# One block for three stages: waits on single semaphores in place of two meetings of all engines, SBUF as one arena

## The diff under test

The three stages become functions that only emit each engine's instructions, and one block at the end calls the three in a row for every engine. An engine goes from one stage to the next without meeting the others; where it needs something of the stage before, it waits on that stage's semaphore. SBUF tensors that change hands lie at fixed places of one arena. Along with that, the stores of keys and queries send the low rows first and count low and high rows on semaphores of their own; the load of `mb_f` goes out ahead of the other loads of the second stage, and that of `x_f` behind them; the tanh of the gates moves from the end of the first stage's ScalarE program to its step of the third chunk of keys. The diff, without its changes of indentation:

```diff
+Stage = namedtuple("Stage", "sync gpsimd scalar vector tensor sems")
+def carve(arena, at, shape, dt):
+    size = prod(shape) * (4 if dt in (F32, I32) else 2)
+    view = arena[:, at // 2:(at + size) // 2]
+    if dt != F16:
+        view = view.bitcast(dt)
+    names = "abcd"[:len(shape)]
+    sizes = dict(zip(names, shape))
+    return view.rearrange(f"p ({' '.join(names)}) -> p {' '.join(names)}", **sizes)
+ARENA = 91136
+AT_STAGE = {1: 0, 0: 8192, 2: 16384}
+AT_W = {"k": 24576, "v": 32768, "q": 40960}
+AT_SPILL, AT_PAIR_H, AT_PAIR_L = 49152, 57344, 65536
+AT_OUT_H, AT_MASK, AT_ONES = 73728, 86016, 90112
+AT_PROBS = {(0, 0): AT_STAGE[1], (0, 1): AT_W["k"], (1, 0): AT_W["v"], (1, 1): AT_PAIR_H}
+AT_SUMS = (AT_PAIR_L, AT_OUT_H)
...
@@ project, stores @@
-                store(K, "K", 0, keys_stored[0])
+        store(K, "K", 0)
...
-                def store(out, kind, c, stored):
+        def store(out, kind, c):
                     sp.wait_ge(lo_done, LOS[number(kind, c, GROUPS - 1)] + 1)
                     hi, lo = out_h[:, hi_buffer(kind, c)], out_l[:, lo_buffer(kind, c)[0]]
-                    for at, src in zip((HI0, HI1, LO), (hi, hi, lo) if kind == "K" else (hi, lo, hi)):
+            low_at, high_at = (LO, (HI0, HI1)) if kind == "K" else (HI1, (HI0, LO))
+            def rows(at, src, stored):
                         for h in range(HG):
                             to = out[at:at + W, h, c] if kind == "K" else out[at:at + W, :, h, :]
-                            sp.dma_start(to, src[h * W:(h + 1) * W]).then_inc(stored, 16)
+                    sp.dma_start(to, src[h * W:(h + 1) * W]).then_inc(stored[f"{kind}{c}"], 16)
+            rows(low_at, lo, low_stored)
+            for at in high_at:
+                rows(at, hi, high_stored)
...
@@ project, end of SyncE's program @@
                 sp.dma_start(Q[ONE_ROW:ONE_ROW + 1, 0].rearrange("o h t -> o (h t)"), shift[:, 0, :]).then_inc(shift_loaded, 16)
-                sp.wait_ge(rows_stored, 16 * ROW_DMAS)
-                sp.wait_ge(queries_stored, 16 * STACK_DMAS)
-                for c in range(CC):
-                    sp.wait_ge(keys_stored[c], 16 * STACK_DMAS)
...
@@ project, ScalarE @@
                     if kind == "K" and c >= 2 and at == 0:
-                        act.wait_ge(keys_stored[c - 2], 16 * STACK_DMAS)
+                act.wait_ge(high_stored[f"K{c - 2}"], HIGHS)
...
                         if c == 3:
-                            act.wait_ge(keys_stored[2], 16 * STACK_DMAS)
-                            act.wait_ge(keys_stored[3], 16 * STACK_DMAS)
+                    act.wait_ge(low_stored["K2"], LOWS)
+                    act.wait_ge(low_stored["K3"], LOWS)
                         act.activation(V[:, c * ST + at, :], bank, ACT.Copy).then_inc(values_out, 1)
...
-                    if n in SPILL_STEPS:
-                        spill_hi_of(SPILL_STEPS.index(n))
+            if (kind, c, at) == ("K", 2, 0):
                 act.wait_ge(gates_loaded, 16 * 2)
                 act.activation(gate[:, 1, :], gate[:, 0, :], ACT.Tanh)
+            if n in SPILL_STEPS:
+                spill_hi_of(SPILL_STEPS.index(n))
...
@@ attend, SyncE @@
-                sp.dma_start(x_f[:], x.rearrange("(s p) d -> p s d", p=P)).then_inc(x_loaded, 16)
-                sp.dma_start(bv_f[:], bv.partition_broadcast(P)).then_inc(bv_loaded, 16)
                 sp.dma_start(mb_f[:], mb.rearrange("o (p c) -> (o p) c", p=P)).then_inc(mb_loaded, 16)
+        sp.wait_ge(before["rows_stored"], before["rows"])
+        sp.wait_ge(before["set_free"], HG * len(SETS))
+        for name in ("Q0", "K3"):
+            sp.wait_ge(before["high_stored"][name], before["highs"])
+        sp.dma_start(bv_f[:], bv.partition_broadcast(P)).then_inc(bv_loaded, 16)
                 for stored in spill_stored:
                     sp.wait_ge(stored, 16 * w_spilled.shape[0] // len(spill_stored))
+        sp.dma_start(x_f[:], x.rearrange("(s p) d -> p s d", p=P)).then_inc(x_loaded, 16)
...
@@ attend, GpSimd @@
+        pool.wait_ge(before["bank_filled"], before["steps"])
+        pool.wait_ge(before["set_free"], HG * len(SETS))
+        for name in ("K2", "K3"):
+            pool.wait_ge(before["high_stored"][name], before["highs"])
...
@@ attend, ScalarE @@
+        act.wait_ge(before["c3_split"], 2)
                 for u in range(UNITS):
...
+            if u == PAIRS:
+                for stored in spill_stored:
+                    act.wait_ge(stored, 16 * w_spilled.shape[0] // len(spill_stored))
...
                 act.wait_ge(den_done, QUADS + 1)
-                act.activation(den[:], banks[:, DEN_BANK, :], ACT.Copy)
+        act.activation(den[:], banks[:, DEN_BANK, :], ACT.Copy).then_inc(den_copied, 1)
...
@@ attend, VectorE @@
+        dve.wait_ge(before["rows_stored"], before["rows"])
                 dve.memset(selector[:], 0.0).then_inc(zeros_ready, 1)
...
@@ attend, TensorE @@
+        def stacked(name):
+            pe.wait_ge(before["high_stored"][name], before["highs"])
+            pe.wait_ge(before["low_stored"][name], before["lows"])
...
@@ attend, TensorE, slot(n) @@
+            elif n == 0:
+                pe.wait_ge(before["values_out"], JT)
+                pe.wait_ge(before["set_free"], HG * (len(SETS) - 1) + 1)
+                stacked("K3")
...
@@ attend, TensorE, scores(u, q) @@
+            if n == 0:
+                pe.wait_ge(before["rows_stored"], before["rows"])
+                stacked("Q0")
+            if g == 0 and q == 0 and j % ST == 0:
+                stacked(f"K{j // ST}")
                     if p == 0 and q == 0:
                         pe.wait_ge(shift_loaded, 16 * (g + 1))
+            if n < SCORE_RING:
+                pe.wait_ge(before["values_out"], JT - ST + n + 1)
...
@@ attend, TensorE, values(u, jj) @@
+            if u == 0 and jj == 0:
+                pe.wait_ge(before["values_out"], JT)
+                pe.wait_ge(before["set_free"], HG * len(SETS))
...
@@ ffn @@
+        sp.wait_ge(before["den_done"], before["sums"] - 2)
                 sp.dma_start(b2_f[:], b2.partition_broadcast(P)).then_inc(b2_loaded, 16)
...
+        pool.wait_ge(before["pv_done"], before["values"] - 3)
+        pool.wait_ge(before["sum_copied"], GROUPS)
                 pool.memset(lr_l[:], 1.0).then_inc(zeros_ready, 1)
...
                         controller(0)
+                pe.wait_ge(before["w_loaded"], 16 * 8)
                         first()
...
+        pe.wait_ge(before["den_copied"], 1)
+        pe.wait_ge(before["o_copied"], GROUPS)
                 turn_den(0)
                 turn_heads(0)
...
@@ build, one block in place of three; sync, gpsimd, scalar and vector alike @@
+        with nc.Block() as block:
+            @block.tensor
+            def _(pe):
+                projected.tensor(pe)
+                attended.tensor(pe)
+                fed.tensor(pe)
```

More of the change, by code:

```diff
@@ L9 @@
+from collections import namedtuple
 from contextlib import ExitStack
+from math import prod
 import concourse.bass as bass
@@ new lines, in project @@
+    stats = sb("stats", [P, ST, 6], F32)
+    moments = sb("moments", [P, 3, ST], F32)
+    small = sb("small", [P, 5, ST], F32)
+    loaded = [[sem(f"loaded{i}{h}") for h in range(2)] for i in range(STAGES)]
+    consts_loaded = sem("consts_loaded")
+    gates_loaded = sem("gates_loaded")
+    ident_zero = sem("ident_zero")
+    ident_ready = sem("ident_ready")
+    pads_ready = sem("pads_ready")
+    ones_ready = sem("ones_ready")
+    bias_ready = sem("bias_ready")
+    spread_loaded = sem("spread_loaded")
@@ new lines, in project @@
+    spread_ready = sem("spread_ready")
+    split_hi = sem("split_hi")
+    split_lo = {n: sem(f"split_lo_{n}") for n in SPLITS}
+    ln_step = sem("ln_step")
+    sqrt_done = sem("sqrt_done")
+    bank_filled = sem("bank_filled")
+    hi_done = sem("hi_done")
+    lo_done = sem("lo_done")
+    values_out = sem("values_out")
+    set_filled = sem("set_filled")
+    set_free = sem("set_free")
+    turn_filled = sem("turn_filled")
+    turn_left = sem("turn_left")
+    neg_max_ready = sem("neg_max_ready")
@@ new lines, in split_to, with hi_buffer, lo_buffer, bank_of @@
+    def split_to(name, pairs, w):
+        return pairs[:, PAIR[name]] if name[0] == "c" else w[name]
+    def hi_buffer(kind, c):
+        return 2 if kind == "Q" else c % 2
+    def lo_buffer(kind, c):
+        turn = ["K0", "Q0", "K1", "K2", "K3"].index(f"{kind}{c}")
+        return turn % 2, [None, None, low_stored["K0"], low_stored["Q0"], low_stored["K1"]][turn]
+    def bank_of(n):
+        return banks[:, RING + n % RING if STEPS[n][0] == "T" else n % RING, :]
+    def sets_of(c):
+        return [i for i, item in enumerate(SETS) if item[0] == c]
@@ L672, in attend @@
+    return Stage(sync, gpsimd, scalar, vector, tensor, {
+        "bank_filled": bank_filled, "steps": len(STEPS), "values_out": values_out, "set_free": set_free,
```

(191 more changed lines are left out.)

1752 lines of the change are left out of this document (769 added, 983 removed).

## The computation

```python
def reference(x, ctx, mask, g_xattn, g_ffn, Wq, bq, Wk, bk, Wv, bv, m1, m2, mb, w1, w2, b2):
    x = x + tanh(g_xattn[0]) * attention(layernorm(x), ctx, ctx, mask, Wq, bq, Wk, bk, Wv, bv)
    x = x + tanh(g_ffn[0]) * ffn(layernorm(x), m1, m2, mb, w1, w2, b2)
    return x

def attention(x_q, x_k, x_v, mask, ...):
    q, k, v = heads(x_q @ Wq.T + bq), heads(x_k @ Wk.T + bk), heads(x_v @ Wv.T + bv)
    scores = einsum('bhqw,bhkw->bhqk', q, k) / sqrt(32) - 10000.0 * (1.0 - mask)
    return merge(einsum('bhqk,bhkw->bhqw', softmax(scores), v))

def ffn(x, m1, m2, mb, w1, w2, b2):
    quant_mask = argmax(einsum('bl,lxy->bxy', x @ m1, m2) + mb, axis=-1)   # 32 groups of 64
    relu = max(einsum('ai,aji->aj', x, w1p[j, quant_mask]), 0)
    return einsum('ai,aij->aj', relu, w2p[j, quant_mask]) + b2
```

## Where the time went without the edit

| | |
|---|---|
| time, median of 3 runs | 455.24 us (454.01 to 456.9) |
| profiled execution | 453.42 us; span of its slowest core 451.6 us |
| spans of the 8 cores | 443.3 to 451.6 us |
| PE busy | 406.1 us (90%) |
| DVE busy | 348.6 us (77%) |
| POOL busy | 245.9 us (54%) |
| ACT busy | 212.1 us (47%) |
| median from issue to landing, spilled weights stored by GpSimd (w_spilled<-spill_pair) | 8.7 us |
| median from issue to landing, low rows of the stacks (K_stack<-V) | 7.8 us |

### Its profile

How to read it: one execution, slowest core, us unless ns; L and a number is a source line. 1 busy time by engine, 2 the same in 40 slices (tenths; PEclk the granted TensorE clock), 3 DMA queues, 4 the chain that set the end, 5 groups by cost and what they waited for, 6 DMA issues and landing times. The chain is left out here.

```text
span 451.6 us, 6038 instructions; the slowest of 8 cores (443.3 to 451.6 us)
## 1 busy us (share of the span) xinstructions
PE 406.1 (90%) x2150; PEld 148.8 (33%) x2150; DVE 348.6 (77%) x682; ACT 212.1 (47%) x369; POOL 245.9 (54%) x127
## 2 busy tenths in 40 slices
PE   1999999999916799999999999999937799999997
PEld 0343343343401122222222222222223454555543
DVE  2648998999925588898888888568548979989782
ACT  3454426434143667677767667898920111111100
POOL 1074467998442678998989799888842001001000
PEclk9999999999976899999999999999977999999999
DMA  7989999999935500050005000350000000000000
GB/s 192 280 228 253 238 154 308 310 295 312 326 127 153 193 1 1 14 174 0 2 1 188 0 1 0 89 173 21 1 24 1 0 1 19 6 0 25 0 25 23
DMA packets 25422, 46.98 MB, mean 104 GB/s; under 512 B 4256, under 2 KB 14128, under 8 KB 25136
## 3 DMA queue, kind: packets, MB, share of 16 engines
q1 hardware_dynamic: 20784, 29.81, 24.1%
q0 software_dynamic: 4608, 16.78, 12.4%
HBM read 29.11 MB, written 9.44 MB: 85 GB/s over the span
## 5 line engine op out<-in xcount | busy, mean ns | idle before, releaser
L866 ACT ACTIVATE probs<-banks 128x512 f32<-128x512 f32 x256 | 135.0, 600 | 53.1 <-PE banks L979 51.7
L895 DVE TENSOR_REDUCE maxima<-banks 128x1 f32<-128x512 f32 x144 | 93.7, 687 | 23.8 <-PE banks L962 23.0
L979 PE MATMUL banks<-Q_stack,K_stack 98*128 98x512 f16 x256 | 86.2, 391 | 15.2 <-PEq L271 12.1
L494 DVE CUSTOM_DVE_ANT_0 banks<-banks,mask_b 128x512 f32<-128x512 f32 x112 | 73.9, 723 | 5.8 <-PE banks L653 5.8
L989 PE MATMUL banks<-probs,V 128*32 128x512 f32 x512 | 69.5, 608 | 0.6 <-ACT heads L854 0.6
L818 POOL TENSOR_TENSOR quad_sum<-probs 128x1536 f32<-128x1536 f32 (+1 forms) x16 | 50.8, 3175 | 27.7 <-ACT probs L866 27.7
L962 PE MATMUL banks<-K_stack,Q_stack 97*128 97x512 f16 x144 | 56.7, 394 | 1.6 <-DVE maxima L895 0.6
L979 PEld LDWEIGHTS banks<-Q_stack,K_stack 98*128 98x128 f16 x256 | 22.9, 98 | 104.1 <-ACT probs L866 74.0
L913 DVE TENSOR_TENSOR banks<-banks,probs 128x512 f32<-128x512 f32 (+1 forms) x59 | 48.3, 818 | 9.9 <-ACT probs L866 9.6
L823 POOL TENSOR_TENSOR quad_sum<-quad_sum,probs 128x1536 f32<-128x1536 f32 (+1 forms) x16 | 50.8, 3176 | 5.0 <-ACT probs L866 2.9
L828 POOL TENSOR_TENSOR quad_sum<-quad_sum,probs 128x1536 f32<-128x1536 f32 (+1 forms) x15 | 48.5, 3233 | 2.5 <-ACT probs L866 0.4
(11 more groups left out here) (164 smaller groups left out, 626.3 us busy)
## 6 DMA issues: line engine op xcount, KB each, us to landing
stage<-in_w POOLq DMA_DIRECT2D x16, 512.0 KB, 11.5
K_stack<-w_spilled SPq DMA_DIRECT2D x6, 1024.0 KB, 7.2
stage<-in_ctxT SPq DMA_DIRECT2D x8, 512.0 KB, 9.1
K_stack<-out_h SPq DMA_DIRECT2D x32, 128.0 KB, 7.6
w_spilled<-wq_pair POOLq DMA_DIRECT2D x8, 512.0 KB, 9.8
w_spilled<-spill_pair POOLq DMA_DIRECT2D x8, 512.0 KB, 8.7
K_stack<-V SPq DMA_DIRECT2D x16, 128.0 KB, 7.8
w_l<-w_spilled SPq DMA_DIRECT2D x2, 1024.0 KB, 11.4
```

Source lines behind the costliest of these rows:

```text
L494: dve.tensor_tensor_reduce(out=bank, in0=bank, in1=mask_b[:, c * N:(c + 1) * N], scale=1.0, scalar=LOWEST, op0=ALU.add, op1=ALU.max, accum ...
L866: act.activation(probs[:, u % 2, jj, h, :], banks[:, score_bank(SCORES * u + q), :], ACT.Exp).then_inc(exp_done, 1)
L895: dve.tensor_reduce(maxima[:, g, column:column + 1], bank, AX_X, ALU.max).then_inc(slot_free, 1)
L979: pe.matmul(banks[:, score_bank(n), :], K[0:ROWS, h, j // ST, g, j % ST * P:(j % ST + 1) * P], Q[0:ROWS, g, h, :], start=True, stop=True). ...
```

## Timing with the edit

The edit saved 4.2% of the run time.

The changed kernel takes 436.31 us (435.57 to 437.68) against 455.51 us (454.01 to 456.9): a ratio of 0.9584, 95% interval 0.9553 to 0.9616, or 19 us. The profiled execution took 437.68 us. Its spans by core are 431.4 to 435.9 us, where those before were 443.3 to 451.6 us. All times here are medians over executions at the usual clock; a few, in which the cores of one die were granted a lower clock and ran some per cent longer, are left out.

What follows compares the result with a forecast made beforehand. TensorE is busy 90% of the span, so the time to win lies in its idle time at the two meetings: 455.2 - 10.6 (first meeting) - 4.0 (bias load) - 2.0 (second meeting) = 438.6 us, range 434.5 to 443.0.

Steps and rivals of the forecast that it cites:

- bias load: Behind the first meeting: ScalarE's 4.17 us wait for the small bias load, until 148.30, goes; returns 4.0 us.
- second meeting: All wait for GpSimd's subtraction, ending at 331.35; removing the meeting saves 2.0 of 2.1 us on the end-setting path.
- first meeting: Before the first score: TensorE idles 12.13 us until 138.41; removing the meeting and storing low rows first saves 10.6 us.
- the last product of the values: Ahead of the first meeting: its records look incomplete, so TensorE's true end was taken as 127.5.
- the shift: Operand of the first score, the last to be sent: issued by 119.55, so nothing needed is as late as the meeting.
- The way to slower: First scores wait until the last spill store lands, 142.1, 3.7 us later; 459 us without other gains; slower by over 1%: 0.02.

## Looking back

### Why the prediction was right, and which of its terms missed

The forecast was 438.6 us, within 434.5 to 443.0; the kernel takes 436.3. The direction and the main mechanism were right. The sum had three terms, and the runs price each by a ratio to the kernel before (0.9584 for the whole change, 19 us). Taken one after the other, the early bias load is worth 5.6 us, the store order with the rest 4.1, the second meeting 1.0 and the first meeting 8.3.

**The main cause: the first meeting, and how late GpSimd reached it.** The prediction read that nothing the first score needs is as late as the meeting, and took 10.6 us for the gap. On the slowest core the first score moved from 138.41 to 128.34 us, 10.07 us, and TensorE's idle time ahead of it from 12.13 to 1.61. With the first meeting put back alone the kernel took 444.9 us, 8.3 us more than the changed one (ratios 0.9767 and 0.9584): the largest single price, shown by a run. There the first score came 4.44 us behind the end of GpSimd's last spill store issue, as before the change (134.12 to 138.41, 4.29 us). The gap also cost beyond its length, which the sum left out: TensorE's clock was granted at 0.64 of full speed in the 5.8 us behind it and at 0.62 with the meeting put back, against 1.00 in the changed kernel, where the first eight exponentials take 4.03 us instead of 5.10.

Another part of the gap had been the lateness of that store: the low key rows, stored last, held ScalarE's evictions, these its conversions of spilled weights, and these GpSimd. With both meetings standing but the new order of stores and loads the kernel took 445.7 us, 9.7 us below the kernel before by the ratios, of which the early bias load alone is worth 5.6; the 4.1 us left, a difference of two runs with some 2 us of uncertainty, are put down to the store order with the tanh that moved along, in no run alone. Without a meeting the time shows no worth of the store order (437.3 us with the low rows last again, ratio 0.9592): GpSimd's late store then holds nobody. So the order paid mainly because all engines had to wait for GpSimd.

**The size of the gap was in part luck.** The prediction cut the 12.13 us of idle time down because it took the last product of the values to end at 127.5, its records being incomplete (138.41 less 127.5 would be 10.9, not 10.6). They are complete: the values take 16 tiles times 4 slices in each of three products, and the profile before has all 64 of each, as this one:

```profile
L118 PE MATMUL banks<-wv_pair,pair_h 128*128 128x512 f16 x64 | 24.4, 382 | 0.0
```

In the changed kernel ScalarE's last eviction starts 0.04 us behind the end of the last recorded product (126.76, 126.72). So TensorE stood still from 126.28 on in the kernel before. That the gap then shrank by 10.5 us on this core, close to the 10.6, is chance: 1.61 us of it were left by a wait for the shift, which the prediction did not count, and on the other seven cores the idle time fell to 0.37 us or less.

**The bias load: right, but sized too small.** The prediction gave 4.0 us for ScalarE's wait of 4.17 us behind the meeting. The early load alone, in the kernel before, took 5.6 us off (450.5 us, ratio 0.9878, 0.9864 to 0.9892). The trace of that run shows 4.4 of them on the core that the prediction read, between the first score and the second group's maxima, and as little as 0.1 on others, where the wait had been 1.3 to 2.3 us; the remainder was not placed. In the changed kernel the load went out 7.3 us before it was used on that core, not some 20 as forecast, and was still in time.

**The second meeting: this step failed.** The prediction let TensorE's restart, 2.1 us earlier, reach the end, and counted 2.0 us. TensorE did restart 2.10 us earlier relative to the copy of the denominators (0.64 us behind its start, not 2.74), but the first normalized rows came only 0.36 us earlier. In between lies a scaling of 128x16 numbers on VectorE, 0.28 us before and 2.00 after, since it now ran beside GpSimd's subtraction, which the meeting had kept ahead of it, and beside the two fills that follow. On core 7 it ends within 0.04 us of the second fill's end in both kernels, and that end moved by 0.36 us. With that work of GpSimd moved to VectorE the scaling fell to 0.23 us, but VectorE's own subtraction was then held for 3.53 us by GpSimd's previous instruction, and the time stayed at 436.2 us. The Trainium skill, "SBUF — State Buffer" (section "SBUF: two separate sides"), describes the ports that VectorE and GpSimd share as an exclusive lock for a whole instruction: a VectorE instruction in a mode that uses two ports, or one with two SBUF inputs against a GpSimd instruction that reads SBUF, and a GpSimd instruction do not share it, and the one that comes second blocks. The trace agrees in that the held instructions end 0.04 and 0.54 us after GpSimd's (316.14 against 316.10, 311.88 against 311.34); in which mode the scaling ran, no trace here shows. The hold lasted over three instructions of GpSimd in a row.

What the old second meeting was worth is 0.3 to 1.0 us by the traces, the more on the cores where TensorE's clock fell to 0.50 behind it; by times it is 1.0 us, with an uncertainty of about two. A second meeting alone, put back into the changed kernel, is dearer: the kernel took 439.5 us, 2.6 us more, and the engines went on 3.15 us behind GpSimd's last work instead of 0.35. In that kernel GpSimd's spill stores belong to the block that ends there.

**A condition that was read too narrowly.** The prediction held that the shift, sent by 119.55 in the trace before, would be there in time. In the profiled execution of the changed kernel, the eight key stores ahead of it in SyncE's queue took 9.47 us to issue, the shift went out at 124.75, and TensorE waited 1.61 us for it on that core, 0.36 or 0.37 us on two others and not at all on the rest. With the low rows stored last again the shift went out by 118.16 on every core, and none waited.

**The way to slower, that the single waits hold the first score until the last spill store has landed,** did not happen: the first score started 1.07 us ahead of that store's issue.

The forecast landed 2.3 us high because the terms that were too small (the bias load by 1.6 us, the way to the meeting by about 2 us, 8.3 and 4.1 against 10.6) outweighed the one that was too large (the second meeting, by 1.0 us by the times and 1.0 to 1.7 by the traces). That errors of both signs cancelled in part is luck, and each of these sizes carries up to some 2 us of uncertainty.

### What to carry to other kernels

A meeting of engines costs what the engine that comes last costs; look for that engine, here GpSimd with work that nothing behind the meeting needed, and either let it run on past the meeting or bring it there sooner: here the second was worth some 4 us with the meetings and nothing measurable without. Behind a gap such as the first one here (6.9 to 12.1 us), count the slower TensorE clock (0.50 to 0.68 over the next 5.8 us) and the wait for the first loads as part of its price. Work that a meeting kept apart runs side by side once the meeting is gone, so look at what VectorE and GpSimd will then share before counting a restart as a gain.

### What the runs showed of the hardware that was not expected

- The end of a block cost more in the kernels in which GpSimd had issued DMAs in it, even ones long past. With the spill stores in the same block, some 180 us earlier, GpSimd went on 3.03 us after its last instruction; with them in a block of their own, 0.38 us. Right behind such stores the first score came 4.07 to 4.55 us after the last issue, on all cores of the four kernels with a first meeting. What GpSimd does in that time, and that the stores are what it does it for, the runs do not show by themselves.
- A VectorE instruction of 0.23 us took 2.00 us beside GpSimd's subtraction and fills, on all eight cores alike. On one core of the run with the first meeting back it got in between: 1.07 us, ended at 320.09, where GpSimd's subtraction ended at 320.06 and its fills were still to come.
- The gain was not the same on all cores: the first score moved by 7.0 to 12.8 us, since the wait at the meeting differed (first scores at 132.90 to 138.41 before, 123.95 to 128.34 after), and the metric takes the slowest.
